# Sparse attention behind a mixture of experts: the first head group's copies reordered, table copies moved into the expert stage, maxima spread further ahead, unread matmuls added

## The diff under test

- The steps K and G run in another order: the last key chunk (G 2) comes before G 3, and a fourth K step makes q0 for the last query tile too. There are 8 strips where there were 6.
- Group 0's query rows in qp come straight from q0 (four DMAs for the first three tiles, four ScalarE copies for the last), and its keys from k0 by two DMAs and two ScalarE copies. q_held and k_held carry groups 1 to 3 alone, k_held in two parts (group 1's 32 rows, then the rest).
- The tables of kz[1] and kz[2] are copied from kz[0] in SBUF, one head at a time for both, once the expert weights under them have been used. Before, they went through the DRAM tensor t_held, kz[2] only behind the keys of group 1.
- From unit 1 on the A steps of unit u + 2 start within unit u: its first three are spread over unit u, where before two were, and N and M come earlier or apart.
- M's copy to qp was one VectorE instruction for two slots. It is now one on VectorE and one on ScalarE.
- 11 products of 128x384 whose result nothing reads are put on TensorE: 3, 2 and 1 around the second layer norm's last transposes and projections (`BUSY`), and one before each of strips 2 to 6 (`BESIDE`).

```diff
-STRIPS = 6
+STRIPS = 8
+BUSY, BESIDE = (3, 2, 1), (0, 0, 1, 1, 1, 1, 1, 0)
...
-FIRST = (("Q", 0, MID), ("K", 0, MID), ("K", MID, TOK))
+FIRST = (("Q", 0, MID), ("K", 0, MID), ("K", MID, TOK), ("Q", MID, OWN))
...
-LEAD_MB = (6, 7, 4, 5, 6, 7, 4, 5, 6, 7)
+LEAD_MB = (6, 7, 4, 5, 6, 7, 4, 5, 7, 6, 4)
...
+RAMP_STEPS = [("K", 0, 2), ("G", 0, 2), ("G", 0, 3), ("K", 0, 3), ("A", 0, 0), ("A", 0, 1), ("V", 0, 1), ("A", 0, 2),
+              ("A", 0, 3), ("N", 0, 0), ("M", 0, 0), ("A", 1, 0), ("A", 1, 1)]
 
 
 def late_steps():
-    steps = [("K", 0, 2), ("G", 0, 3), ("A", 0, 0), ("A", 0, 1), ("V", 0, 1), ("A", 0, 2), ("G", 0, 2), ("A", 0, 3),
-             ("N", 0, 0), ("A", 1, 0), ("M", 0, 0), ("A", 1, 1)]
-    for u in range(UNITS - 1):
-        more = u + 1 < UNITS
-        steps += [("A", u + 1, 2)] * more
-        steps += [("S", u, 0)]
-        steps += [("A", u + 1, 3)] * more
-        steps += [("S", u, 1)]
-        if u:
-            steps += [("P", u - 1, i) for i in range(len(PARTS))] + [("O", u - 1, 0)]
-        steps += [("S", u, 2)]
-        steps += [("N", u + 1, 0), ("M", u + 1, 0)] * more
-        steps += [("S", u, 3)]
-        steps += [("W", u - 1, 0)] * (u > 0)
-        steps += [("S", u, 4)]
-        if u + 2 < UNITS:
-            steps += [("A", u + 2, 0), ("S", u, 5), ("A", u + 2, 1)]
-        else:
-            steps += [("S", u, 5)]
+    steps = RAMP_STEPS + [("S", 0, 0), ("A", 1, 2), ("S", 0, 1), ("A", 1, 3), ("N", 1, 0), ("S", 0, 2), ("M", 1, 0),
+                          ("S", 0, 3), ("S", 0, 4), ("A", 2, 0), ("S", 0, 5), ("A", 2, 1)]
+    for u in range(1, UNITS - 1):
+        more = u + 2 < UNITS
+        steps += [("A", u + 1, 2)] * (u == 1)
+        steps += [("S", u, 0), ("A", u + 1, 3), ("N", u + 1, 0), ("S", u, 1)]
+        steps += [("A", u + 2, 0)] * more
+        steps += [("P", u - 1, i) for i in range(len(PARTS))] + [("O", u - 1, 0), ("M", u + 1, 0)]
+        steps += [("A", u + 2, 1)] * more
+        steps += [("S", u, 2), ("S", u, 3), ("W", u - 1, 0), ("S", u, 4)]
+        steps += [("A", u + 2, 2)] * more
+        steps += [("S", u, 5)]
         steps += [("Y", 0, 1)] * (u == 1)
...
-POOL_STEPS = [("K", 0, 1), ("G", 0, 0), ("G", 0, 3), ("G", 0, 1), ("G", 0, 2), ("Y", 0, 1)]
-SPLIT = {0: 1, 3: 2, 1: 3, 2: 4}
...
-            for t in range(3):
-                eng.dma_start(copy_of(q_held, t)[:, :, part], qa[:, t // 2, part].bitcast(F32)).then_inc(q_out[c], 16)
+            by_row = q_held.rearrange("(m t) n -> m t n", t=3)
+            eng.dma_start(by_row[32:, 1:3, part], qa[32:, :, part].bitcast(F32)).then_inc(q_out[c], 16)
+            eng.dma_start(by_row[32:, 0, part], qa[32:, 0, part].bitcast(F32)).then_inc(q_out[c], 16)
+
+        def key_head(r):
+
+            return slice(32 * (r % 2), 32 * (r % 2) + KQ), slice(32 * r, 32 * r + KQ)
...
-            sp.wait_ge(kz_ready, GH)
-            sp.dma_start(t_held, kz[0].rearrange("p r c -> p (r c)").bitcast(F32)).then_inc(t_out, 16)
-            sp.wait_ge(t_out, 16)
-            sp.wait_ge(h_ps, 2 * E + 2 * KE)
-            sp.dma_start(kz[1].rearrange("p r c -> p (r c)").bitcast(F32), t_held).then_inc(k_table[1], 16)
+            for r in range(GH):
+                sp.wait_ge(kz_ready, r + 1)
+                sp.wait_ge(h_ps, 2 * E + 2 * (KE // 2 if r < 2 else KE))
+                for rows in ((slice(24, P),), (slice(0, 32), slice(56, P)))[r % 2]:
+                    n = rows.stop - rows.start
+                    sp.dma_start(kz12[rows, :, r, :].bitcast(F32), kz0[rows, r, :].bitcast(F32)
+                                 .unsqueeze(1).broadcast_to([n, 2, KC])).then_inc(k_table, 16)
 
             def rows_of(held):
 
                 return held.rearrange("(j s x) n -> s x j n", s=2, x=KQ)
 
-            def pairs_in(lo, hi, done):
+            def pairs_in(pairs, part, done):
                 for s in range(2):
-                    sp.dma_start(qp[32 * s:32 * s + KQ, lo:hi, :].bitcast(F32),
-                                 rows_of(q_held)[s][:, lo:hi, :]).then_inc(done, 16)
+                    sp.dma_start(qp[32 * s:32 * s + KQ, pairs, part].bitcast(F32),
+                                 rows_of(q_held)[s][:, pairs, part]).then_inc(done, 16)
 
             def keys_in(g):
                 for s in range(2):
                     rows = kz[g % KZ][32 * s:32 * s + KQ, :, :].rearrange("p (j s) n -> p s j n", s=2)[:, s, :, :]
                     sp.dma_start(rows.bitcast(F32), rows_of(k_held)[s][:, 2 * g:2 * g + 2, :]).then_inc(k_rows[g], 16)
 
+            def keys_out(rows, done):
+                by_row = k_held.rearrange("(m t) n -> m t n", t=3)
+                sp.dma_start(by_row[rows, 0:2, :], ka[rows, :, :].bitcast(F32)).then_inc(done, 16)
+                sp.dma_start(by_row[rows, 2, :], ka[rows, 0, :].bitcast(F32)).then_inc(done, 16)
+
+            sp.wait_ge(q_table, 16)
+            sp.wait_ge(qk_ready, 1)
+            for r in range(GH):
+                to, of = key_head(r)
+                sp.dma_start(qp[to, r // 2, 0:MID].bitcast(F32), q0[of, 0:MID].bitcast(F32)).then_inc(q_first, 16)
             sp.wait_ge(split_ready, SPLIT[0])
             tokens_out(sp, 0)
             sp.wait_ge(qk_ready, 2)
             sp.wait_ge(k0_ready, 2)
-            for r in range(GH):
-                sp.dma_start(kz[0][32 * (r % 2):32 * (r % 2) + KQ, r, :].bitcast(F32),
-                             k0[32 * r:32 * r + KQ, :].bitcast(F32)).then_inc(k_rows[0], 16)
-            sp.wait_ge(q_table, 16)
-            for c in range(2):
-                sp.wait_ge(q_out[c], 3 * 16)
-            pairs_in(0, 2, q_rows[0])
+            for r in (2, 3):
+                to, of = key_head(r)
+                sp.dma_start(kz[0][to, r, :].bitcast(F32), k0[of, :].bitcast(F32)).then_inc(k_rows[0], 16)
             sp.wait_ge(split_ready, SPLIT[2])
-            for t in range(3):
-                sp.dma_start(copy_of(k_held, t)[GH:, :, :], ka[32:, t % 2, :].bitcast(F32)).then_inc(k_out, 16)
-            pairs_in(2, 4, q_rows[1])
-            sp.wait_ge(k_table[1], 16)
-            sp.wait_ge(k_out, 3 * 16)
+            keys_out(slice(32, 64), k_out[0])
+            sp.wait_ge(q_out[0], 2 * 16)
+            pairs_in(slice(2, 4), slice(0, MID), q_rows[0])
+            sp.wait_ge(k_table, 6 * 16)
+            sp.wait_ge(k_out[0], 2 * 16)
             keys_in(1)
-            pairs_in(4, NP, q_rows[2])
-            sp.dma_start(kz[2].rearrange("p r c -> p (r c)").bitcast(F32), t_held).then_inc(k_table[2], 16)
-            sp.wait_ge(k_table[2], 16)
+            sp.wait_ge(split_ready, SPLIT[3])
+            tokens_out(sp, 1)
+            sp.wait_ge(q_out[1], 2 * 16)
+            pairs_in(slice(2, 4), slice(MID, OWN), q_rows[1])
+            keys_out(slice(64, P), k_out[1])
+            pairs_in(slice(4, NP), slice(0, OWN), q_rows[2])
+            sp.wait_ge(k_out[1], 2 * 16)
             keys_in(2)
...
+                elif kind == "M":
+                    rows, own = bank[wk.misc()][0:2 * GH, 0:PW], 2 * (g // PAIRS)
+                    misc_full(act, wk)
+                    act.wait_ge(q_table, 16)
+                    if g == 0:
+                        S.activation(qp[MAX_ROWS, own, pair(g % PAIRS)], rows, ACT.Copy).then_inc(top_ready, 1)
+                    act.wait_ge(top_ready, g + 1)
+                    S.activation(qp[MAX_ROWS, own + 1, pair(g % PAIRS)], rows, ACT.Copy).then_inc(m_used[wk.misc()], 1)
...
-            wk.run(layer1, [("K", 0, 2)])
+            wk.run(layer1, RAMP_STEPS[0:1])
             xn2T_out(1)
-            wk.run(layer1, [("G", 0, 3), ("G", 0, 1), ("V", 0, 1)])
-            act.wait_ge(split_ready, SPLIT[3])
-            tokens_out(act, 1)
-            wk.run(layer1, [("G", 0, 2)])
+            wk.run(layer1, RAMP_STEPS[1:2])
+            act.wait_ge(qk_ready, 2)
+            act.wait_ge(k0_ready, 2)
+            for r in (0, 1):
+                to, of = key_head(r)
+                S.activation(kz[0][to, r, :], k0[of, :].bitcast(F32), ACT.Copy).then_inc(k_first, 1)
+            wk.run(layer1, RAMP_STEPS[2:4] + [("V", 0, 1)])
+            act.wait_ge(q_table, 16)
+            act.wait_ge(qk_ready, 3)
+            for r in range(GH):
+                to, of = key_head(r)
+                S.activation(qp[to, r // 2, MID:OWN], q0[of, MID:OWN].bitcast(F32), ACT.Copy).then_inc(q_rest, 1)
             wk.run(layer1, [step for step in STEPS if step[0] not in "KGV"])
...
                 elif kind == "M":
-                    misc_full(dve, wk)
-                    if g == 0:
-                        dve.wait_ge(q_table, 16)
-                    both = slice(2 * (g // PAIRS), 2 * (g // PAIRS) + 2)
-                    V.tensor_copy(qp[MAX_ROWS, both, pair(g % PAIRS)], bank[wk.misc()][0:2 * GH, 0:PW]
-                                  .unsqueeze(1).broadcast_to([2 * GH, 2, PW])).then_inc(m_used[wk.misc()], 1)
+                    if g:
+                        misc_full(dve, wk)
```

(103 more changed lines are left out.)

## The computation

```python
xn = _layernorm(x)
x = x + _L0_attn_ref(xn, ...) + _L0_ffn_ref(xn, ...)      # experts: silu(a) * g, 8 experts, top 2
xn = _layernorm(x)
# _L1_attn_ref: q, k, v = split(xn @ c_attn_w + c_attn_b); 16 heads, head size 8
w = einsum('bhnqd,bhnkd->bhnqk', fq, fk) * scale + fmask   # fk = strided keys, then the block's own
w = softmax(w, axis=-1)
o = einsum('bhnqk,bhnkd->bhnqd', w, fv)
x = x + o @ c_proj_w + c_proj_b + real(ifft(fft(xn) @ w_freq)) + bias
```

## The kernel as it stood

| | before |
|---|---|
| time, median of 2 runs | 150.88 us (149.3 to 152.46) |
| profiled execution: its own time, span of its slowest core | 151.45 us, 149.7 us |
| span of the 8 cores | 147.1 to 149.7 us |
| mean granted TensorE clock of the cores | 0.916 to 0.943 of full speed |
| busy share of the span | TensorE 90%, weight load 77%, VectorE 65%, ScalarE 52%, GpSimd 26% |
| maxima steps on qp and kz, VectorE reduce 128x768 | 952 ns each, 26 of them, 23.6 us |
| exp of the score steps, 128x512 | 599 ns each, 48 of them, 27.1 us |

### One profiled run, no edit

The page is one execution under the profiler, slowest core; times in us unless marked ns, Lnnn a source line. Parts: engine busy times, 40 slices in busy tenths (PEclk is TensorE's granted clock), DMA queues, the critical chain, the costliest instruction groups (busy, mean ns, idle before and its releaser), DMA issues.

```text
span 149.7 us, 2891 instructions; the slowest of 8 cores (147.1 to 149.7 us)
## 1 busy us (share of the span) xinstructions
PE 134.5 (90%) x1047; PEld 114.6 (77%) x1047; DVE 97.8 (65%) x247; ACT 78.4 (52%) x165; POOL 39.5 (26%) x68
## 2 busy tenths in 40 slices
PE   5967999999999999999869999289998988989982
PEld 4745999988999999999757768268676775768741
DVE  0568998994657878865755387156679696787032
ACT  3116968546418776258844204313746657466940
POOL 3260361590778862000646200000030000000000
PEclk9999999999999999999997555555999999999998
DMA  6799990000000594655015255396240000000002
GB/s 86 203 311 295 279 358 11 0 0 7 0 0 0 170 299 176 272 181 246 0 54 163 72 166 174 86 252 269 76 89 2 0 0 0 4 0 0 4 0 70
DMA packets 6549, 16.37 MB, mean 109 GB/s; under 512 B 1118, under 2 KB 2664, under 8 KB 6024
## 3 DMA queue, kind: packets, MB, share of 16 engines
q1 hardware_dynamic: 5940, 15.98, 34.5%
q10 hardware_dynamic: 596, 0.22, 0.6%
HBM read 10.56 MB, written 3.51 MB: 94 GB/s over the span
## 4 chain that ended last, share of the span: by engine, by line
PE 57%; DVE 17%; DMA 10%; ACT 6%; issue 3%; POOL 3%; SPq 2%; DVEq 0%
PE banks L1116 56%; DMA k_held<-ka 4%; DMA x_tok<-x_dram 4%; DVE mx L1046 3%; ACT experts L507 2%; DMA W1s<-k_held 2%; DVE actT L964 2%; POOL ln L674 1%; DVE xn L841 1%; DVE stats L846 1%; SPq L427 1%; DVE gt L893 1%; DVE zs L903 1%; POOL zl L701 1%; PE banks L1208 1%
## 5 line engine op out<-in xcount | busy, mean ns | idle before, releaser
L507 ACT ACTIVATE experts<-banks 128x512 f32<-128x512 f32 x48 | 27.1, 599 | 22.3 <-PE banks L1116 21.6
L1046 DVE TENSOR_REDUCE mx<-banks 128x2 f32<-128x768 f32 x26 | 23.6, 952 | 7.0 <-PE banks L1116 6.9
L589 ACT ACTIVATE sil<-banks,pack 128x384 f32<-128x384 f32 (+1 forms) x32 | 16.8, 528 | 18.6 <-PE banks L1116 18.5
L1116 PE MATMUL banks<-xh,W1s 128*128 128x384 f32 (+1 forms) x128 | 25.6, 321 | 0.3 <-DVE actT L964 0.2
L964 DVE SCALAR_TENSOR_TENSOR actT<-banks,pack,sil 128x384 f32<-128x384 f32 (+1 forms) x32 | 17.3, 549 | 6.8 <-ACT sil L589 6.3
L1116 PE MATMUL banks<-experts,actT 128*128 128x128 f32 x160 | 20.6, 276 | 0.0
L1116 PEld LDWEIGHTS banks<-xh,W1s 128*128 128x128 f32 x128 | 19.5, 190 | 1.2 <-ACT xh L466 0.5
L1116 PEld LDWEIGHTS banks<-experts,actT 128*128 128x128 f32 x160 | 19.5, 191 | 0.2 <-issue 0.2
L1116 PE MATMUL banks<-xl,W1s 128*128 128x384 f32 (+1 forms) x64 | 14.7, 311 | 0.6 <-DVE xl L858 0.6
L1116 PE MATMUL banks<-W1s,qp 128*128 128x512 f32 (+1 forms) x32 | 10.5, 415 | 4.5 <-DMA W1s<-k_held 3.3
L949 DVE SCALAR_TENSOR_TENSOR x_tok<-banks,w,x_tok 128x128 f32<-128x128 f32 x40 | 11.8, 345 | 3.7 <-PE banks L1116 2.9
(11 more groups left out here) (218 smaller groups left out, 213.3 us busy)
## 6 DMA issues: line engine op xcount, KB each, us to landing
W1s<-t_held SPq DMA_DIRECT2D x2, 1536.0 KB, 8.6
experts<-experts_dram SPq DMA_DIRECT2D x7, 384.0 KB, 12.9
qp<-qp SPq DMA_DIRECT2D x1, 1792.0 KB, 8.3
t_held<-kz SPq DMA_DIRECT2D x1, 1536.0 KB, 5.1
pack<-pack_dram SPq DMA_DIRECT2D x1, 1028.0 KB, 15.5
k_held<-ka SPq DMA_DIRECT2D x3, 288.0 KB
pack<-pack_dram SPq DMA_DIRECT2D x1, 578.5 KB, 9.9
q_held<-qa SPq DMA_DIRECT2D x3, 192.0 KB, 2.7
```

Source lines behind the costliest of these rows:

```text
L507: S.activation(pT[:, n % 8, :], bank[score_bank(n)[0]], ACT.Exp).then_inc(p_ready, 1)
L589: S.activation(sil[:, u % 2, 0:n], bank[2 * (u % 2)][:, 0:n], ACT.Silu, bias=b1[:, j, e:e + 1]).then_inc(sil_ready, 1)
L1046: V.tensor_reduce(best, scores.rearrange("p (k r n) -> p r k n", k=3, r=2), AX.XY, ALU.max).then_inc(a_used, 1)
L1116: return pe.matmul(o, l, r_, start=first, stop=last, **k)
```

## Forecast, written ahead of the run

It took 79 to 105 us as bound by half-clock TensorE and one key wait. 5.8 + 3 + 0.5 - 1 (keys late) - 1.5 = 6.8 us, 6.5 kept: 144.4 us, range 139.5 to 149.5.

## Timing with the edit

Run time went up by 0.87%.

| | before | after |
|---|---|---|
| time, median of all its runs | 152.29 us (25 runs, 149.3 to 162.7) | 151.68 us (26 runs, 150.4 to 153.1) |
| ratio after to before | | 1.0087, 95% interval 1.0051 to 1.0122 |
| profiled execution: its own time, span of its slowest core | 151.45 us, 149.7 us | 151.62 us, 149.5 us |
| mean granted clock of the cores | 0.916 to 0.943 | 0.943 to 0.954 |

The ratio leaves slow runs out, and since the runs of the kernel before scatter more, those kept of it lie low: the ratio says 0.9% slower, although the two medians of all runs say 0.4% faster. In a second comparison beside the kernel before (4 runs), the change gave 151.74 us and a ratio of 0.9972 (0.990 to 1.0044). So the change lies between 0.4% faster and 0.9% slower; it is not a gain of the size forecast.

A forecast was written before the change was run, and what follows sets the result against it.

The forecast's parts named there:

- What bounds the stretch: About 79 to 105 us: TensorE busy at a granted clock of 0.50, plus one wait for group 1's keys.
- Unit 1 lost 5.8 us: M of unit 1 to M of unit 2 took 12.1 us against 6.3 us for the next; 5.8 us counted as gain.
- If the clock stays up, 3 us: Stretch from 80 to 93 us, at 0.50: unread products fill the idle time, giving back an estimated quarter, 3 us.
- An estimated 2.5 us: TensorE cost of 11 unread products and two strips with mask products, partly in holes; 1.5 us of it counted.
- The finer spread gives 0.5 us over the later units: Later units: spreading the maxima more finely gives perhaps 0.5 us.
- the six small ScalarE copies: Cost side: six more small copies on ScalarE, called short together with the fourth K step, given no size.
- The strongest rival that the prediction named: Clock falls anyway, added products cost double, small DMAs delay group 0's rows: 151.5 us; chance of within 2% 0.16.

## Afterwards

### Why the prediction was wrong

The forecast was 144.4 us with a range of 139.5 to 149.5 us; measured were 151.7 us.

**The main cause.** The change removed a wait of TensorE and filled the time with work of its own at half clock. The clock still fell, only later on most cores. Ahead of the first M step (the one that writes unit 0's maxima beside the queries) TensorE stood still for 1.55 us, waiting for VectorE, and between 1.3 us after that hole began and 2.1 us after it ended the clock went from 1.00 to 0.50 (2.4 to 1.2 GHz), at 84 to 87 us, and stayed there for 14 to 17 us. In that stretch two strips (maxima steps on the small tiles, with a mask product each), with one unread product, took 3.7 us where two direct maxima steps (those that read qp and kz) take 1.5 us. So TensorE came for the keys of group 1 at 97.46 us on the slowest core, where before it had started on them at 98.03 us, wait included. With that hole filled by eight more unread products, the two strips back to direct steps and M's copy put back on VectorE alone, the kernel took 142.24 us instead of 151.74 us, and the clock stayed at 1.00 on all cores up to 137 us. So a gain of the size forecast was there, and these three things hid it.

**What bounds the stretch**, TensorE at half clock and one wait for the keys of group 1: right. The clock of 0.50 and the wait of 3.33 us stood there as described, and the change did remove the wait: no DMA of keys is in the chain after, and their load was issued eleven microseconds sooner.

**"Unit 1 lost 5.8 us", taken as the gain.** Here the prediction failed first. It took the distance between the M steps of units 1 and 2 (12.1 us against 6.3 us) as time that would come back with the keys' wait. Only 3.33 us of it was that wait. The rest goes mostly with the half clock, which on that core lasted until 104.4 us, so it could not come back unless the clock stayed up; the sum counted it whatever the clock did. With the clock low the distance shrank to 8.2 us, 3.9 us less; with the three edits and the clock up it was 6.0 us. And M of unit 1 itself came 3.0 us later, so of the 5.8 us about 1 us was left at M of unit 2. The two strips are most of that delay: with direct steps in their place M of unit 1 came at 93.4 us, against 95.8 us in the changed kernel and 92.3 us in the kernel before (medians of the cores). A distance between two marks is a gain only if the first mark stays where it was.

**"If the clock stays up, 3 us".** It did not stay up, and the sum counted the term in full. The products were put into the holes around the second norm, and those holes did close (from 72 to 80 us TensorE was busy for 7.76 of 8 us, before for 5.85), about half of it by other parts of the change, as the kernel without unread products shows (6.83 us). The hole of 1.55 us behind them was left. It comes from the chain reduce 0.96 us, two small VectorE instructions, then M, and could have been expected from the order of steps in the diff: A, A, N, M with nothing between, where the kernel before had an A step between N and M. Its trace had the warning too: on the two cores where TensorE, still at full clock, had stood still for 1.02 and 1.10 us ahead of that same M, the clock fell right there, at 85.4 and 85.5 us. The prediction went by the rows of one core. Eight more products in that hole alone made the kernel 3.1 us faster, about the 3 us of the estimate; that the two agree is luck in part, since seven cores fell to half clock again at 91.3 to 94.1 us. The Trainium skill, "TensorE: Matmul & The Clock Gate", section "Terms", puts the penalty of a throttled stretch at about its length times (1 - K/N), K/N being the granted share of the clock. The mean length at 0.50 fell from 14.9 to 4.7 us a core, so an estimate by that formula of the Trainium skill is 10.2 x 0.5 = 5.1 us; measured were 3.8 us in the median of the core spans and 3.1 us in time. The slowest core counts for the time, and it still spent 10.2 us at half clock; besides, in part of the stretch TensorE was busy for only 3.5 us of 4 (92 to 96 us, changed kernel), so its waits for VectorE and ScalarE are in that length too.

**"An estimated 2.5 us" for 11 products and two strips, 1.5 us of it felt.** Mis-sized. The two strips, with the unread product ahead of one, alone cost 2.7 us of time, and taking out all 11 unread products gained 1.6 us. The prediction kept the double price for its rival: a strip with its unread product holds TensorE for 2.0 us at 0.50 (90.06 to 92.08 us), and a direct step for 0.74 us at 0.50 and 0.40 us at 1.00.

**"The finer spread gives 0.5 us over the later units".** The spread works. With M on VectorE alone a unit is 6.10 us against 6.34 us before, 0.24 us a unit. But the change moved half of M's copy to ScalarE as well. That copy waits for VectorE's half and stands ahead of four exps; against the kernel with M on VectorE alone it held ScalarE's next exp back by 0.29 us in each unit and lengthened the part behind the 37th exp by 0.67 us. The prediction did not price this copy at all; the six small ScalarE copies that it called short are those of group 0's keys and queries. M's copy is short as well, 0.37 us, but it lies on the loop. The Trainium skill, "TensorE: Matmul & The Clock Gate", section "Architectural detail: the array is 16× 32×32, not 1× 128×128", says that ScalarE's queue is strictly first in, first out. The trace agrees: the exp started at 124.92 us, as soon as the copy ended that had started at 124.52 us after a wait of 0.34 us for VectorE.

**The strongest rival that the prediction named** had the right things: a clock that falls all the same, added products at double price in a stretch bound by TensorE, and 151.5 us for it. Only the small DMAs that it added to them did no harm: no wait of TensorE from 76 to 142 us is put down to a DMA on the slowest core. A time within 2% of the kernel before had a chance of 0.16, against 0.80 for the gain.

What stays open is whether the change is 0.9% slower at all: the second comparison has 0.9972 with an interval that holds 1. The part of the traces that is slower on every core after the change is what the M copy on ScalarE acts on, 0.04 us a unit and 0.54 us behind the 37th exp (8.41 against 7.87 us). Whether the copies through SBUF instead of the DRAM tensor t_held bring anything was not tried alone. Nor was it tried whether the eight products in the hole would do without the other eleven, or whether a useful step moved into the hole would serve as well.

### What to carry to other kernels

When a wait is to be removed, ask when the engine will arrive there after the change, and price what now stands ahead of it at the clock that the stretch really has. Look for the last hole ahead of the stretch, on all cores: here eight unread products in it brought 3.1 us, while eleven in other places cost 1.6 us, though they kept an early fall of the clock off one core in three of ten runs. A small copy that is moved to a less busy engine should be put where it does not wait, or behind the work that the loop waits for; share of busy time (ScalarE 52%) says nothing about that.

### What the runs showed of the hardware

- The granted clock was either 0.50 or 1.00 in the eight traces, never between. The Trainium skill, "TensorE: Matmul & The Clock Gate", section "Part 1: The HAM clock gate (the "warmup" mystery)", says the same of the gate (K is 4 or 8 of 8). The same section of the Trainium skill also tells of a limiter that takes a die to 13/16 of the clock once three of its cores run dense matmuls. The trace of the kernel with the three edits does not show it: all eight cores ran at 1.00 for at least 129 us on end, with TensorE busy for 93% of the slowest core's span.
- A hole in TensorE's work does not decide by its length alone. Around a hole of 1.55 us the clock fell on all cores of the changed kernel. With that hole filled, it fell on seven cores around or behind the next one, 1.12 us ahead of the M step of unit 1. With six strips and M on VectorE as well, it did not fall, although that next hole was longer, 1.39 us on core 1. What tells the last two apart was not tried.
- The three edits brought 9.5 us together and 7.5 us one by one. With the hole filled alone the cores still spent 4.7 us on average at half clock in the second block's attention; with all three, none before 137 us. That this is where the other 2 us come from is likely and was not shown.
